# Second cross attention's loop: the work of each step ordered by halves of the columns

**Profiler page.** How to read it: one execution, slowest core, us unless ns; L and a number is a source line. 1 busy time by engine, 2 the same in 40 slices (tenths; PEclk the granted TensorE clock), 3 DMA queues, 4 the chain that set the end, 5 groups by cost and what they waited for, 6 DMA issues and landing times. The chain is left out here.

```text
span 1899.9 us, 43802 instructions
## 1 busy us (share of the span) xinstructions
PE 1582.3 (83%) x17944; PEld 1174.6 (62%) x17944; DVE 1114.5 (59%) x2517; ACT 814.9 (43%) x1528; POOL 292.1 (15%) x435
## 2 busy tenths in 40 slices
PE   3999999568767769699999999999987788764788
PEld 2777777445545653477777767767753466564677
DVE  4566565433446548676676676676732646636864
ACT  2666666313225316455555555555521233213521
POOL 2333333112110002021121121121101110001000
PEclk9999999869869889899999999999987779766899
DMA  2211110030033120100000000000013000004600
GB/s 78 82 45 50 50 49 12 5 103 1 0 122 128 56 66 8 28 16 14 29 16 14 28 16 14 28 16 14 2 45 137 1 1 1 0 1 145 211 2 13
DMA packets 55115, 78.17 MB, mean 41 GB/s; under 512 B 8105, under 2 KB 37357, under 8 KB 54926
## 3 DMA queue, kind: packets, MB, share of 16 engines
q1 hardware_dynamic: 54926, 75.48, 12.5%
HBM read 73.88 MB, written 0.52 MB: 39 GB/s over the span
## 5 line engine op out<-in xcount | busy, mean ns | idle before, releaser
L2673 ACT ACTIVATE y<-l1x_psS_loop 128x512 f32<-128x512 f32 (+1 forms) x208 | 124.1, 597 | 238.6 <-PE l1x_psS_loop L2617 229.3
L2635 PE MATMUL l1x_psO_loop<-l1x_ch,l1x_el 128*128 128x193 f16 (+1 forms) x832 | 205.8, 247 | 0.0
L2631 PE MATMUL l1x_psO_loop<-l1x_ch,l1x_eh 128*128 128x193 f16 (+1 forms) x832 | 205.8, 247 | 0.0
L2633 PE MATMUL l1x_psO_loop<-l1x_cl,l1x_eh 128*128 128x192 f16 (+1 forms) x832 | 205.1, 247 | 0.0
L2718 DVE TENSOR_REDUCE l1x_tops<-l1x_psM_loop 128x4 f32<-128x512 f32 (+1 forms) x208 | 139.7, 671 | 109.2 <-PE l1x_psM_loop L2595 109.0
L2725 DVE TENSOR_TENSOR l1x_el<-y,l1x_eh 128x512 f16<-128x512 f32 (+1 forms) x208 | 140.6, 679 | 39.7 <-ACT l1x_eh L2674 37.6
L2617 PE MATMUL l1x_psS_loop<-l1x_qAh,l1x_ct 128*128 128x512 f16 (+1 forms) x416 | 124.8, 382 | 4.4 <-ACT l1x_eh L2674 2.2
L2595 PE MATMUL l1x_psM_loop<-l1x_ct,l1x_qAh 128*128 128x128 f16 (+1 forms) x832 | 112.2, 217 | 18.9 <-DVE l1x_tops L2718 18.9
L576 ACT ACTIVATE l0x_e<-l0x_psS,l0x_rn 128x1024 f32<-128x1024 f32 x104 | 115.7, 1113 | 25.8 <-PE l0x_psS L473 24.6
L2674 ACT ACTIVATE l1x_eh<-l1x_psS_loop 128x512 f16<-128x512 f32 (+1 forms) x208 | 123.2, 592 | 0.0
L2414 POOL TENSOR_SCALAR l1x_rstd<-l1x_aggr 128x1 f32<-128x1 f32 x117 | 38.8, 332 | 530.0 <-DVE l1x_aggr L2404 529.5
(11 more groups left out here) (519 smaller groups left out, 4481.6 us busy)
## 6 DMA issues: line engine op xcount, KB each, us to landing
l1f_w<-in_c_l_experts SPq DMA_DIRECT2D x32, 512.0 KB, 4.6
l0f_w<-in_c_l_experts SPq DMA_DIRECT2D x36, 384.0 KB, 3.7
l1x_raw<-in_c_ctx SPq DMA_DIRECT2D x9, 672.0 KB
l1x_raw<-in_c_ctx SPq DMA_DIRECT2D x9, 576.0 KB
l0x_cA<-in_c_ctxT SPq DMA_DIRECT2D x24, 192.0 KB, 2.4
l0x_cB<-in_c_ctxT SPq DMA_DIRECT2D x48, 96.0 KB, 2.6
l0x_cA<-in_c_ctxT SPq DMA_DIRECT2D x8, 256.0 KB, 2.8
l0x_cB<-in_c_ctxT SPq DMA_DIRECT2D x16, 128.0 KB, 3.0
```

The source lines that it names most:

```text
L2631: pe.matmul(psO[:, o:o + VW], eh[0:keys, e, cols], ch[0:keys, s, n, 0:VW], start=first, stop=False, skip_group_check=True)
L2633: pe.matmul(psO[:, o + 1:o + VW], eh[0:keys, e, cols], cl[0:keys, s, n, :], start=False, stop=False, skip_group_check=True)
L2635: ins = pe.matmul(psO[:, o:o + VW], el[0:keys, e, cols], ch[0:keys, s, n, 0:VW], start=False, stop=(n == KT - 1), skip_group_check=True)
L2673: act.activation(e32[0:keys, c, :], ps, ACT.Exp)
```

**Starting point.**

- median of three runs: 1901.39 us
- the profiled execution's own time: 1901.71 us
- its span in the trace: 1899.9 us
- busy over the span: TensorE, VectorE, ScalarE, GpSimd: 83%, 59%, 43%, 15%
- busy from 1000 to 1080 us, in the loop: TensorE, VectorE, ScalarE: 76.45, 55.51, 42.77 of 80 us
- TensorE clock granted there: 1.00 of full speed

**Task.**

```python
def _L1_xattn_ref(x, context, g_x, b_x, g_c, b_c, Wq, Wk, Wv, Wo):
    B, N, _ = x.shape
    M = context.shape[1]
    xn = layer_norm(x, g_x, b_x)
    cn = layer_norm(context, g_c, b_c)
    q = (xn @ Wq).reshape(B, N, H, DH).transpose(0, 2, 1, 3)
    k = (cn @ Wk).reshape(B, M, H, DH).transpose(0, 2, 1, 3)
    v = (cn @ Wv).reshape(B, M, H, DH).transpose(0, 2, 1, 3)
    sim = jnp.einsum('bhid,bhjd->bhij', q, k) * jnp.float32(1.0 / np.sqrt(DH))
    attn = jax.nn.softmax(sim, axis=-1)
    out = jnp.einsum('bhij,bhjd->bhid', attn, v)
    return out.transpose(0, 2, 1, 3).reshape(B, N, INNER) @ Wo
```

**Modification.** In each step TensorE's work is arranged in two rounds, one for each half of the columns. A round holds half of the step's m jobs, the score of tile n and the weighing of tile n - 1 for its half, and at most one t job behind the score. Before, both scores came ahead of both weighings, and m and t jobs were put in between one by one. On VectorE the first half of the m jobs is taken at the step's start and the others behind `stage1`, ahead of the second half's `lo_half`; `stage2` comes last, as before. With four m jobs this is VectorE's order of before; with two, the second one moves behind `stage0`, the first `lo_half` and `stage1`. The code ahead of the loop (main is False) gets the same order as before, written in another way.

```diff
--- before.py
+++ after.py
@@ -2643,15 +2643,25 @@
                             ms, ts = m_jobs(n, main), t_jobs(n, main)
                             work = []
                             if main:
-                                work = [(score, n, 0), (score, n, 1)] + ([(weigh, n - 1, 0), (weigh, n - 1, 1)] if n else [])
-                            for k in range(max(len(work), len(ms), len(ts))):
-                                if k < len(ms):
-                                    side(ms[k], b, j, slot, turn)
-                                if k < len(work):
-                                    what, tile, c = work[k]
+
+                                work = [((score, n, c), (weigh, n - 1, c)) if n else ((score, n, c),) for c in range(2)]
+                            turns_of = lambda jobs, k: jobs[k * len(jobs) // 2:(k + 1) * len(jobs) // 2]
+                            for k in range(2):
+                                mine = turns_of(ms, k)
+                                for job in mine[0:1]:
+                                    side(job, b, j, slot, turn)
+                                for i, (what, tile, c) in enumerate(work[k] if main else ()):
                                     what(tile, c, b, s)
-                                if k < len(ts):
-                                    side(ts[k], b, j, slot, turn)
+                                    if i == 0:
+                                        for job in ts[k:k + 1]:
+                                            side(job, b, j, slot, turn)
+                                        for job in mine[1:]:
+                                            side(job, b, j, slot, turn)
+                                if not main:
+                                    for job in mine[1:]:
+                                        side(job, b, j, slot, turn)
+                                    for job in ts[k:k + 1]:
+                                        side(job, b, j, slot, turn)
                         if main:
                             weigh(KT - 1, 0, b, s)
                         spread_shift(j, turn)
@@ -2729,19 +2739,23 @@
                         s = 1 - slot
                         for n in range(KT if main else KT + 2):
                             ms = m_jobs(n, main)
-                            for job in ms[0:2]:
+                            if not main:
+                                for job in ms:
+                                    take(job, turn)
+                                for m in [n] * (n < KT):
+                                    stage2(m, j, slot)
+                                continue
+                            for job in ms[0:len(ms) // 2]:
                                 take(job, turn)
-                            if main:
-                                for m in tiles(n):
-                                    stage0(dve, m, j)
-                                lo_half(n, 0, b, s)
-                                for m in tiles(n - 1):
-                                    stage1(dve, m, j)
-                            for job in ms[2:]:
+                            for m in tiles(n):
+                                stage0(dve, m, j)
+                            lo_half(n, 0, b, s)
+                            for m in tiles(n - 1):
+                                stage1(dve, m, j)
+                            for job in ms[len(ms) // 2:]:
                                 take(job, turn)
-                            if main:
-                                lo_half(n, 1, b, s)
-                            for m in (tiles(n - 1) if main else [n] * (n < KT)):
+                            lo_half(n, 1, b, s)
+                            for m in tiles(n - 1):
                                 stage2(m, j, slot)
 
                         dve.wait_ge(bM.taken, bM.left(bM.names[-2], turn))
```

**Outcome.** About level: a run takes 0.44% more time than it did.

With the change the kernel takes 1908.6 us (median of 8 runs, 1903.37 to 1911.09); the kernel before, with the runs made beside it, takes 1900.32 us (8 runs, 1894.6 to 1907.25). The ratio is 1.0044, with a 95% interval of 1.0024 to 1.0064: about 8 us slower, 5 to 12 by the interval.

A forecast was written before the change was run, and what follows sets the result against it. TensorE was taken to bound the kernel where the change acts, so only waits could move: -7.5 + 5 + 3.7 + 2.4 = +3.6 us, forecast as 1904 us, range 1895 to 1911 us.

The forecast's parts named there:

- The forecast's own sum of +3.6 us: TensorE's loop waits: -7.5 us taken off, then 5, 3.7 and 2.4 us added; forecast as 1904 us.
- The mechanism: TensorE's loop: a 1.00 us weighing between two turns covers the first's wait, but makes the second half's score 1.00 us later.
- Removed: in a step that turns two context tiles: TensorE, between two turns: a half's weighing, 1.00 us, covers the longest wait of 0.6 us; about 7.5 us off.
- Kept: the wait at the fourth maxima job of a step with four: TensorE, four-job steps: 18.9 us of waits stay, as VectorE's order and TensorE's work ahead of that job are unchanged.
- Added: VectorE about half a microsecond late for a step with four maxima jobs: Ahead of four-job steps: VectorE has 0.47 us in hand; 0.3 us at two steps in each of 8 turns, 5 us.
- Added: the shift, handed over at a turn's end: Turn's end: 0.54 us in hand against 1.00 us lost, so 0.46 us in 8 turns, 3.7 us.
- Added: the turn's start: Turn's start: a lo half ends after weighing may begin, and the first turned tile is later; 0.3 us a turn, 2.4 us.

**Why the prediction was right in its direction and too small.**

It had 1904 us, a little slower and most likely within 0.2%; the change measured 1.0044 times the time before (1.0024 to 1.0064), about 8 us slower, inside the range of 1895 to 1911 us. So the direction came true, but not the outcome with the highest chance (0.42 within 0.2%): it was slower by more than that, which had 0.38. The forecast's own sum of +3.6 us, added to 1901.39 us, gives 1905.0 us and not 1904. The mechanism was right. The sizes were not: by TensorE's gaps the added waits came to 22.3 us where 11.1 were forecast, and the removed ones to 11.5 where 7.5 were, so that part of the error cancelled by luck.

The main cause of the loss is the place of the second half's score. It was put behind the first half's weighing, 1.00 us of TensorE's work, and so its exponential on ScalarE and VectorE's work behind that exponential come later in the step. With TensorE's new order alone the loop's seven turns, from the first turn's end to the eighth's, took 523.4 us, against 511.1 us before and 522.3 us with the whole change; with VectorE's new order alone they took 511.1 us. A wait is sized here by the gap from one TensorE matmul's start to the next one's, less the usual distance; over all eight turns the terms came out so:

- *Removed: in a step that turns two context tiles, the second turning waits until ScalarE has emptied the bank of the first; 7.5 us.* This wait did go, all 24 times. Between starts it was 11.5 us.
- *Kept: the wait at the fourth maxima job of a step with four.* So it was, 22.9 us before and 22.1 us after.
- *Added: VectorE about half a microsecond late for a step with four maxima jobs, part of it hidden, 0.3 us at two steps of each turn, 5 us.* This is the largest mis-sized term. The lateness was right, but nothing of it was hidden, and each turn has three such steps: 0.51 us each, 12.3 us. VectorE waited 1.09 us for the second half's exponential, where it had not waited before, and took the first maxima after that. With the new order only in the three steps that turn two tiles, the turning's wait went and this one came: 512.4 us against 511.1 us for the seven turns, time ratio 1.0003 (0.9984 to 1.0023). What was to be the gain is given back one step later.
- *Added: the shift, handed over at a turn's end, late by 0.46 us a turn, 3.7 us.* It measured 4.2 us.
- *Added: the turn's start, 0.3 us a turn, 2.4 us.* It measured 2.1 us ahead of the first weighing and 3.7 us for the first turned tile in step 2. With TensorE's order of before in each turn's steps 1 and 12 alone, these waits and the shift's went away, and seven turns took 514.8 us: 7.5 of the 11.2 us lost are made in these two steps.

With the measured sizes the sum is -11.5 + 12.3 + 4.2 + 2.1 + 3.7 = 10.8 us, less 1.3 us that two old waits lost, 9.5 us. From the first score's start to the last weighing's the loop grew from 586.1 to 598.2 us, 12.1 us. The other 2.6 us lie in gaps under 0.1 us each; about 1.7 us of them stand just ahead of and inside the turnings, whose weight loads now wait 56 times for VectorE's lo half of the context (23.4 us in all, most of it beside other matmuls; before, once and 0.2 us). That this makes those gaps was not tested. Nor did a run isolate what is left of the seven turns' loss: 11.2 - 7.5 - 1.3 = 2.4 us belong to the other steps or to steps acting on each other. That they do act on each other was seen: with the order of before in the three steps with two turnings and the new one elsewhere, seven turns took 525.8 us, longer than with either order throughout, because VectorE came late out of a step with the new order into one that had no weighing to hide it.

The removed wait was read from a wait row, whose idle time begins at the end of a matmul's row. The Trainium skill, "Perfetto Trace Analysis", section "Tensor Engine Instruction (MATMUL, LD_WEIGHTS)", says that this end is estimated, so that the time shown is "a model, not a measurement". The trace fits that: matmul rows of 0.22 us start 0.055 us apart, and a wait shown as 0.35 us is 0.51 us between starts.

**What to carry to other kernels.**

When the order on the busiest engine is changed, follow the results that other engines wait for: work put ahead of one of them delays that whole chain, and here the delay showed in the next step, at the first place with too little work to hide it (0.51 us at each of 24 places). Size a wait by distances between starts, above all short ones, count how often it comes in a turn, and look at a turn's first and last steps apart from its middle: here two of them made 7.5 of the 11.2 us that seven turns lost.

**What was not expected of the hardware.**

Matmul rows are longer (0.22 us) than the distance between their starts (0.055 us), and this hides a part of each short wait: 24 waits for ScalarE read 7.5 us in the wait rows and 11.5 us between starts, about 0.17 us more each. Otherwise the engines behaved as the trace of before showed them: TensorE's granted clock stayed at 1.00 of full speed in the loop, with more waits as with fewer.
